# Weights cast by the transfer itself, and softmax denominators copied by ScalarE

### Which function is being tuned?

```python
c_kv = h @ W_dkv + b_dkv                       # 1024 -> 128
c_q = h @ W_dq + b_dq                          # 1024 -> 128
k = (c_kv @ W_uk + b_uk).reshape(bsz, seq, H, SD)
v = (c_kv @ W_uv + b_uv).reshape(bsz, seq, H, DH)
q_base = (c_q @ W_uq + b_uq).reshape(bsz, seq, H, SD)
q_rot = (c_q @ W_qr + b_qr).reshape(bsz, seq, H, DR)
k_rot = (h @ W_kr + b_kr).reshape(bsz, seq, H, DR)
...
scores = jnp.einsum('bqhd,bkhd->bhqk', q, k) / jnp.sqrt(jnp.float32(DH))
attn = jax.nn.softmax(scores, axis=-1)
out = jnp.einsum('bhqk,bkhd->bqhd', attn, v)
return out.reshape(bsz, seq, H * DH) @ W_o + b_o
...
x = L0_attn_h
x = _layernorm(x + attention(x))
# w = int4-rounded kernel, scale = max|kernel| / 7
x = _layernorm(x + (x @ w + bias + (x @ a) @ b))
```

### What does the change do?

Five weights (W_dkv, W_dq, Wkr_jm, Wk_cat, W_uv) are written to their bfloat16 tiles by GpSimd's transfers directly, which cast, each with a semaphore that the first matmul using it waits for. They stand in GpSimd's queue ahead of W_o's copy. The other four conversions stay staged, and become the first 8 steps of the generator that `p0_step` draws from. In `ep_start` the two denominator rows are copied by ScalarE instead of VectorE, and stand behind the two copies of the outputs in the program.

```diff
+    qcv = {}
+    qcv["dkv"] = ("qCVa", dma("gpsimd", wdkv_sb,
+                     dr["W_dkv"].rearrange("(c p) n -> p c n", p=128),
+                     sem="qCVa")["qCVa"])
...
+    qcv["kr"] = ("qCVc", dma("gpsimd",
+                    wkr_sb[:, 0:3072].rearrange("p (c k) -> p c k", k=384),
+                    dr["Wkr_jm"].rearrange("(c p) k -> p c k", p=128),
+                    sem="qCVc")["qCVc"])
+    qcv["kcat"] = ("qCVd", dma("gpsimd", wkcat_sb, dr["Wk_cat"], sem="qCVd")["qCVd"])
+    qcv["uv"] = ("qCVe", dma("gpsimd", wuv_sb, dr["W_uv"], sem="qCVe")["qCVe"])
     conv_jobs = [
         (dr["Wq_cat"], wq_sb[:, 0:1024], 128, 1024),
-        (dr["Wk_cat"], wkcat_sb, 128, 1024),
-        (dr["W_dkv"].rearrange("(c p) n -> p c n", p=128), wdkv_sb, 128, 1024),
-        (dr["W_dq"].rearrange("(c p) n -> p c n", p=128), wdq_sb, 128, 1024),
-        (dr["W_uv"], wuv_sb, 128, 1024),
         (dr["Wqr_jm"], wqr_sb[:, 0:384], 128, 384),
         (dr["a_l"].rearrange("(c p) n -> p c n", p=128), a_sb[:, 0:128], 128, 128),
         (dr["bpad"], bpad_sb[0:32, 0:1024], 32, 1024),
-    ] + [(dr["Wkr_jm"][128 * c:128 * (c + 1), :], wkr_sb[:, 384 * c:384 * (c + 1)],
-          128, 384) for c in range(8)]
+    ]
...
     def p0_gen():
+        for i, (src_ap, dst, pp, w) in enumerate(conv_jobs):
+            par = i % 2
+            ld = dma("sync", wstage[par][0:pp, 0:w], src_ap, sem=qW[par],
+                     waits=([stage_free[par]] if stage_free[par] else []))
+            yield
+            r = cp(dst, wstage[par][0:pp, 0:w], waits=[(qW[par], ld[qW[par]])])
+            stage_free[par] = ("sDV", r["sDV"])
+            yield
...
                 if s == 0:
-                    w.append(("sDV", conv_done))
+                    w.append(qcv["dkv"])
...
         def ep_start(PIDX2):
             lastG = PIDX2 * NKC + NKC - 1
             op_ = 512 * (PIDX2 % 2)
-            c1 = cp(bcast_sb[0:1, 0:512], PS[64:65, 2048:2560],
-                    waits=[("sPE", denb[lastG])] +
-                          ([("sDV", bcf_[PIDX2 - 1])] if PIDX2 > 0 else []))
-            c2 = cp(bcast_sb[32:33, 0:512], PS[64:65, 2560:3072])
-            dnev[PIDX2] = c2["sDV"]
             cp(oun_sb[0:64, op_:op_ + 512], PS[0:64, 2048:2560],
-               waits=[("qOD", norm_[PIDX2 - 2])] if PIDX2 > 1 else [])
+               waits=[("sPE", denb[lastG])] +
+                     ([("qOD", norm_[PIDX2 - 2])] if PIDX2 > 1 else []))
             e = cp(oun_sb[64:128, op_:op_ + 512], PS[0:64, 2560:3072])
             oune[PIDX2] = e["sDV"]
-            return e["sDV"], c2["sDV"]
+            c1 = act(bcast_sb[0:1, 0:512], PS[64:65, 2048:2560], AF.Copy,
+                     waits=[("sPE", denb[lastG])] +
+                           ([("sDV", bcf_[PIDX2 - 1])] if PIDX2 > 0 else []))
+            c2 = act(bcast_sb[32:33, 0:512], PS[64:65, 2560:3072], AF.Copy)
+            dnev[PIDX2] = c2["sAC"]
+            return e["sDV"], c2["sAC"]
...
             if first and PIDX > 0:
-                w += [("sDV", oune[PIDX - 1]), ("sDV", dnev[PIDX - 1])]
+                w += [("sDV", oune[PIDX - 1]), ("sAC", dnev[PIDX - 1])]
```

More of the change, by code:

```diff
@@ L217, in build_program @@
               "qRp0", "qRp1", "qRp2", "qRp3", "qRp4", "qRp5", "qRp6", "qRp7",
+              "qCVa", "qCVb", "qCVc", "qCVd", "qCVe",
               "sPE", "sDV", "sAC", "sGP"):
@@ L301, in build_program @@
     smalls_done = V("qSm")
+    qcv = {}
+    qcv["dkv"] = ("qCVa", dma("gpsimd", wdkv_sb,
+                     dr["W_dkv"].rearrange("(c p) n -> p c n", p=128),
+                     sem="qCVa")["qCVa"])
+    qcv["dq"] = ("qCVb", dma("gpsimd", wdq_sb,
+                    dr["W_dq"].rearrange("(c p) n -> p c n", p=128),
+                    sem="qCVb")["qCVb"])
+    qcv["kr"] = ("qCVc", dma("gpsimd",
[4 more added lines that the diff above has]
+    qcv["uv"] = ("qCVe", dma("gpsimd", wuv_sb, dr["W_uv"], sem="qCVe")["qCVe"])
     conv_jobs = [
         (dr["Wq_cat"], wq_sb[:, 0:1024], 128, 1024),
-        (dr["Wk_cat"], wkcat_sb, 128, 1024),
-        (dr["W_dkv"].rearrange("(c p) n -> p c n", p=128), wdkv_sb, 128, 1024),
-        (dr["W_dq"].rearrange("(c p) n -> p c n", p=128), wdq_sb, 128, 1024),
-        (dr["W_uv"], wuv_sb, 128, 1024),
         (dr["Wqr_jm"], wqr_sb[:, 0:384], 128, 384),
@@ L473, in build_program @@
             mm(PS[:, 2560:3072], wdq_sb[:, 128 * c:128 * (c + 1)],
-               hT[:, 512 * c:512 * (c + 1)], start=(c == 0), stop=(c == 7))
+               hT[:, 512 * c:512 * (c + 1)],
+               waits=([qcv["dq"]] if s == 0 and c == 0 else []),
+               start=(c == 0), stop=(c == 7))
         pe_cq = V("sPE")
@@ L492, in build_program @@
                         w = [("sDV", rope_done)]
+                    if blk == 0 and s == 0:
+                        w.append(qcv["kr"])
                     if blk == 2:
@@ L527, in build_program @@
                 w = [("sAC", ckv_ready), ("sAC", ev_done[bk])]
+                if s == 0:
+                    w.append(qcv["kcat"])
             else:
@@ L547, in build_program @@
                         w.append(("sGP", g0))
+                        w.append(qcv["uv"])
                 elif k == 1:
@@ L584, in build_program @@
     qb_state = dict(cq_free=[last_pa_pe, last_pa_pe], rot_done=rope_done,
-                    qb_bank_free=rope_done, nope_evacs=[0] * NP,
+                    qb_bank_free=max(rope_done, phase0_dv), nope_evacs=[0] * NP,
                     rot_kb=kb_cnt, rq_w1=0)
@@ L715, in ep_chain_gen @@
             wdma0 = dma("gpsimd", rden[PIDX2:PIDX2 + 1, 0:512], bcast_sb[0:1, 0:512],
-                        sem="qBC", waits=[("sDV", c2_dv)] +
+                        sem="qBC", waits=[("sAC", c2_dv)] +
                         ([("qOD", norm_[PIDX2 - 1])] if PIDX2 > 0 else []))
```

### What does the profiler show before the change?

The page is one execution under the profiler, slowest core; times in us unless marked ns, Lnnn a source line. Parts: engine busy times, 40 slices in busy tenths (PEclk is TensorE's granted clock), DMA queues, the critical chain, the costliest instruction groups (busy, mean ns, idle before and its releaser), DMA issues.

```text
span 3294.3 us, 40153 instructions; the slowest of 8 cores (3269.6 to 3294.3 us)
## 1 busy us (share of the span) xinstructions
PE 2565.9 (78%) x10584; PEld 793.0 (24%) x10584; DVE 1257.8 (38%) x1622; ACT 2115.4 (64%) x2353; POOL 226.4 (7%) x388
## 2 busy tenths in 40 slices
PE   0555759989788878898889878898899788988833
PEld 0222312222222222222222222222222222222211
DVE  3267122223443344324432444244333443344344
ACT  0323348888677866787668766876688577877600
POOL 3000000000000000000000000000000000010000
PEclk9666679999898998899889998998899888988866
DMA  5423230001212121202120122012111211121121
GB/s 99 133 76 102 69 75 23 20 19 33 82 36 70 37 82 37 68 28 68 53 74 24 47 70 74 29 44 79 42 60 41 67 47 59 34 76 47 59 90 39
DMA packets 90052, 190.28 MB, mean 58 GB/s; under 512 B 18643, under 2 KB 50644, under 8 KB 89588
## 3 DMA queue, kind: packets, MB, share of 16 engines
q1 hardware_dynamic: 47812, 86.48, 9.0%
q0 software_dynamic: 28208, 76.05, 7.7%
q10 hardware_dynamic: 13824, 25.17, 2.0%
HBM read 144.65 MB, written 51.64 MB: 60 GB/s over the span
## 4 chain that ended last, share of the span: by engine, by line
PE 56%; DVE 18%; issue 10%; DMA 7%; ACT 7%; SPq 1%; DVEq 1%; ACTq 0%; POOL 0%; POOLq 0%
PE PS L234 53%; ACT Psb L246 6%; DVE tA L251 3%; DVE oun_sb L273 3%; PE PS L240 2%; DVE bcast_sb L277 2%; DVE bcast_sb L273 2%; DVE h L251 1%; DMA h<-h 1%; DVE Qsb L257 1%; DMA x_scr<-tA 1%; DMA rotq_scr<-c0s_sb 1%; DMA h<-x_scr 1%; DMA wbuf<-W_dq 1%; DVE Psb L257 1%
## 5 line engine op out<-in xcount | busy, mean ns | idle before, releaser
L246 ACT ACTIVATE Psb<-PS 128x1024 bf16<-128x1024 f32 x2048 | 1978.1, 1041 | 673.2 <-PE PS L234 666.1
L234 PE MATMUL PS<-Psb,Vsb 128*65 128x512 bf16 x4096 | 1369.3, 418 | 187.7 <-DVE oun_sb L273 160.8
L234 PE MATMUL PS<-Qsb,Ksb 64*128 64x512 bf16 x4096 | 845.1, 406 | 64.9 <-ACT Psb L246 57.6
L234 PEld LDWEIGHTS PS<-Psb,Vsb 128*65 128x65 bf16 x4096 | 298.4, 113 | 700.7 <-issue 700.7
L234 PEld LDWEIGHTS PS<-Qsb,Ksb 64*128 64x128 bf16 x4096 | 220.9, 93 | 965.3 <-issue 963.0
L251 DVE TENSOR_TENSOR tA<-PS,h 128x512 f32<-128x512 f32 x128 | 88.5, 691 | 591.1 <-PE PS L234 552.3
L277 DVE RECIPROCAL bcast_sb<-bcast_sb 128x512 f32<-128x512 f32 x64 | 214.3, 3349 | 168.3 <-DMA bcast_sb<-rden 168.3
L273 DVE COPY bcast_sb<-PS 1x512 f32<-1x512 f32 x128 | 87.8, 686 | 454.9 <-PE PS L234 451.8
L240 PE MATMUL PS<-ident_sb,h 128*128 128x128 f32 x512 | 107.2, 368 | 185.3 <-DMA h<-h 111.9
L234 PE MATMUL PS<-wbuf,osb 128*128 128x512 bf16 x512 | 166.9, 412 | 68.4 <-DVE tA L251 52.0
L234 PE MATMUL PS<-wbuf,x1T 128*128 128x512 bf16 x512 | 167.5, 420 | 14.9 <-DVE tA L251 12.4
(11 more groups left out here) (84 smaller groups left out, 1143.9 us busy)
## 6 DMA issues: line engine op xcount, KB each, us to landing
h<-h SPq DMA_DIRECT2D x64, 512.0 KB, 4.2
wbuf<-wo_p POOLq DMA_DIRECT2D x32, 512.0 KB, 6.2
bcast_sb<-rden POOLq DMA_DIRECT2D x128, 128.0 KB, 2.8
x_scr<-tA POOLq DMA_DIRECT2D x32, 512.0 KB, 3.0
wbuf<-wf_p POOLq DMA_DIRECT2D x32, 512.0 KB, 5.8
h<-x_scr SPq DMA_DIRECT2D x32, 512.0 KB, 3.7
out<-tA ACTq DMA_DIRECT2D x32, 512.0 KB, 2.7
o_dram<-oun_sb ACTq DMA_DIRECT2D x64, 128.0 KB, 1.7
```

Of the source, the lines that this page charges most:

```text
L234: e.matmul(o, l, r, start=s1, stop=s2, tile_position=t, skip_group_check=k)),
L246: e.activation(o, i, f, scale=sc, bias=b)),
```

### How fast was the old version?

| | |
|---|---|
| time, median of 2 runs | 3308.11 us (3292.28 to 3323.95) |
| profiled execution | 3295.82 us, span 3294.3 us |
| spans of the eight cores | 3269.6 to 3294.3 us, granted TensorE clock 0.867 to 0.875 |
| busy: TensorE, ScalarE, VectorE, GpSimd | 78%, 64%, 38%, 7% |
| TensorE waiting for the accumulators to be emptied (oun_sb) | 160.8 us in 56 waits |
| the two W_o transfers | issued at 30.30 us, median 27.9 us to landing |
| W_dkv's load, issued before them / W_dq's, issued with them | 6.3 / 26.1 us to landing |
| first evacuation of V | 120.46 us |
| granted clock from 562.5 to 570 us, behind a hand-over | 0.77 |
| ScalarE, exponential over 128x1024 | 1041 ns mean, 2048 times |

### Did it help?

The edit saved 3.9% of the run time.

In runs taken side by side on one chip the kernel after took 3172.20 us (median) and the kernel before 3296.83 us: ratio 0.9611, 95% interval 0.958 to 0.9642, or 128 us less. Some executions of either kernel ran with one die at a lower clock; the ratio leaves them out and the medians don't, which is why the medians are 125 us apart. The profiled execution took 3169.14 us, its slowest core had a span of 3167.6 us, and the granted TensorE clock of the cores was 0.884 to 0.891, where it had been 0.867 to 0.875.

What follows compares the result with a forecast made beforehand. The prediction took the change to act on the serial opening and TensorE's waits at 64 hand-overs. Gains of 28 + 13 + 10 = 51 us, from 3308, gave 3257 us, 8 times in 10 between 3215 and 3292.

Steps and rivals of the forecast that it cites:

- the low clock: Behind TensorE's stand at each hand-over: a shorter stand could spare some of the lower clock, counted as 10 us.
- the opening: Before attention: direct casting loads bring the first V evacuation forward by 33 us, moved conversions return about 5, net 28 us.
- when ScalarE gets to its copies: At each hand-over: ScalarE's copies follow exponentials ending at 560.81 and end about 562.05, against VectorE's 562.23.
- The shorter stand itself: TensorE's 2.94 us wait at each hand-over: about 0.2 us is left as gain, 64 times, 13 us.
- the first V evacuation: In the opening, on VectorE: before at 120.46 us, put at about 87 us, 33 us gained.
- the four conversions moved into the loop: Run as 8 of the loop's steps, they return about 5 us of the opening's gain.
- The feared slower end: Casting transfers take twice the estimate, ScalarE's copies come 0.2 us later per hand-over: about 3320 us; slower by over 2%, 0.03.

### Why was the prediction wrong?

**Main cause of the measured outcome.** The change made the kernel 3.9% faster (ratio 0.9611, 128 us less), three quarters of it at the hand-overs between head pairs. There TensorE stands until the accumulators are emptied: 2.93 us on average before and 1.77 us after, 63 times. The shorter stand gives time twice: TensorE restarts earlier, and it restarts at its high clock more often (the low clock followed 53.5 of 63 stands before, 28.8 after). Call the time from the first exponential of the attention to the end, median of the eight cores, the attention part: it went from 2821 to 2722 us, 99 us less. With the hand-over changed alone and the opening as before, it was 2730 us, and the kernel's ratio 0.9734. That the place of ScalarE's two copies makes this gain was shown by moving them back behind one exponential: the stand was 2.67 us again and the attention part 2814 us. That the clock has a share of its own was shown by leaving the stand of before as it was and filling it with six unused matmuls: the attention part fell by 59 us.

**The direction** was right: faster. The predicted 3257 us, of 3308 before, was 51 us of gain; measured were 128 us, of 3297 before.

**The step that failed: when ScalarE gets to its copies.** The prediction took the exponentials' run of the old trace, which ended at 560.81, 1.42 us after VectorE's first copy began (559.39), and put ScalarE's copies behind all of it, so that "about 0.2 us is left" of each hand-over, 13 us in all. But that run holds the exponential of step 2, and the copies stand in the program ahead of it, behind that of step 1. Narrowed to the time around VectorE's start (558.9 to 559.7 us), the old timeline shows the exponentials of steps 0 and 1 alone, which ended at 559.90, 0.91 us earlier than the run:

```profile
557.96 1.94 ACT L246 ACTIVATE Psb<-PS 128x1024 bf16<-128x1024 f32 x2
```

In the new trace the copies begin 0.60 us after VectorE's, and TensorE's stand falls from 2.94 to 1.73 us, 1.2 us and not 0.2. A merged row of a timeline shows when an engine was busy, not where a new instruction will stand in its order. The kernel with the order that the prediction assumed was built. Its stand, 2.67 us, is 0.26 us shorter than before, so that the prediction's 0.2 us was right for that order; of the 99 us it kept 7, where the prediction had counted 13 for the stand and 10 for the clock.

**The second mis-sized term: the low clock.** The prediction counted 10 us for it. The kernel with filled stands puts one low clock at 2.1 us (59 us for 28 fewer); comparing cores at the same hand-over, those with and without it, puts it at 0.8 to 1.9 us in the kernels measured (about 0.9 in the kernel after, 1.9 in the kernel before). With 24.7 fewer in the kernel after that is 20 to 52 us, a fifth to a half of the 99 us. The trace before had it in plain sight: behind a stand come one to three steps of about 1.54 us instead of 0.92 us (two behind the hand-over shown). A step of 0.92 us is ScalarE's own in stretches without other work, where its exponentials start 0.90 to 0.92 us apart, so little of the loss can be made up later.

**The shorter stand itself.** 1.16 us at 63 hand-overs are 73 us; the 99 us less 20 to 52 for the clock leave 47 to 79, which agrees. It cost ScalarE 1.2 us more work each time, in a place where it had been idle for 2.76 us.

**The opening** was foreseen well in its size. The prediction put the first V evacuation at 87 us (measured 85.90, 120.46 before) and the net gain at 28 us. The start of attention moved by 32 us on the median core, and the opening's change alone measured 19 us (11 to 28) in time. The landings came as estimated: W_dkv, W_kr and W_uv at 41.0, 54.8 and 59.7 us, for 38, 55 and 60. The way to the evacuation was another in part, so that its 87 us were partly luck. W_o, put at 88 us, landed at about 68. What VectorE stood at, ahead of the evacuation, was first a_l's load, for 42.69 us until 72.53, then bpad's and a piece of W_ffn. a_l and bpad are two of the four conversions moved into the loop, for which the prediction had counted only 5 us, behind the evacuation. In the second block of the same core TensorE waited 20.12 us for VectorE, which stood at W_ffn loads and at the scale's trips through DRAM.

**The rivals.** Could the gain be that VectorE has 128 copies fewer to make? With that relief but ScalarE's copies late, only 7 of the 99 us stayed; with VectorE's load put back where TensorE doesn't wait for it, the attention part grew by 6 us in the profiled run and the ratio was 0.9706, so that at most some 30 us could be its share. The feared slower end (casting transfers that take twice as long) didn't come, as the landings show.

**Left open.** Stand and clock don't account for everything. In one kernel VectorE's hand-over was made as long as before by two extra copies, with ScalarE's order as after: the stand was 2.62 us, the low clock followed 46.0 of 63, and the attention part took 2784 us. With ScalarE's copies one exponential later instead, it took 30 us more, at a stand of 2.67 us and 44.5 low clocks. The first kernel's time fits the prices above, the second is 17 to 28 us slower than they give. So the late copies cost something besides the stand and the clock; no run shows what.

### What carries over to other kernels?

Before costing an instruction that is moved to another in-order queue, find its neighbours in the program and look up the end of the one ahead of it; the end of a merged run of rows can be one instruction too late, and here that one instruction was worth 92 us (attention part of 2814 us against 2722). Price a recurring stand of TensorE as its length plus the low clock behind it: look at the durations of the first products after it, and count how often it happens. A wait that can't be removed may be filled with unused matmuls as a test of the clock's share.

### What was not expected of the hardware?

- The low clock followed stands of different length with different frequency, not always or never: 53.5 of 63 at a mean of 2.93 us, 44.5 of 63 at 2.67, 46.0 of 63 at 2.62, 28.8 of 63 at 1.77 us. Six score products in the middle of a stand of the first length brought it to 25.5 of 63.
- These unused matmuls made the kernel 2.0% faster (ratio 0.9798).
- A ScalarE copy of one partition by 512 takes 0.59 us (1.21 us for the two), as one of 128 partitions by 512 (0.597 us), and VectorE needs 0.69 us for its copy of the same row.
- A VectorE cast of 128x1024 float32 took 19.46 us in the old opening and 8.36 us in the new, against 0.69 us later; it started at 10.01 and 21.11 us, and both ended at 29.47 us, just after GpSimd's fill of Vsb (to 28.93 us). The Trainium skill, "SBUF — State Buffer", section "SBUF: two separate sides", says that GpSimd shares a pair of ports with VectorE (where VectorE's instruction runs in a mode of two ports), and that one of them holds the pair as an exclusive lock for a whole instruction; these two rows agree, though no row shows the mode.
